# Activations queued ahead of mask and weight tile 1, these in quarters, and the first norm's sums made by ones matmuls of full width

**Profile.** How to read it: one execution, slowest core, us unless ns; L and a number is a source line. 1 busy time by engine, 2 the same in 40 slices (tenths; PEclk the granted TensorE clock), 3 DMA queues, 4 the chain that set the end, 5 groups by cost and what they waited for, 6 DMA issues and landing times.

```text
span 1050.8 us, 15289 instructions; the slowest of 8 cores (1047.2 to 1050.8 us)
## 1 busy us (share of the span) xinstructions
PE 976.6 (93%) x6666; PEld 629.5 (60%) x6666; DVE 436.0 (41%) x475; ACT 71.7 (7%) x73; POOL 81.8 (8%) x118
## 2 busy tenths in 40 slices
PE   0636899999999999999998999999999999999998
PEld 0213466666666666666665666666666666666665
DVE  3021865556655566656634142222222222212223
ACT  1632100000000000000001000000000000000000
POOL 6000111101011100111000000000000000000000
PEclk9978999999999999999999899999999999999999
DMA  9999699889988899888646065655556545566521
GB/s 139 171 165 169 104 173 169 148 142 156 146 145 147 139 147 146 143 145 147 102 81 111 10 123 119 121 108 94 105 116 121 112 92 104 115 121 117 90 71 44
DMA packets 36691, 129.21 MB, mean 123 GB/s; under 512 B 2704, under 2 KB 3472, under 8 KB 36624
## 3 DMA queue, kind: packets, MB, share of 16 engines
q0 software_dynamic: 31008, 111.16, 66.0%
q1 hardware_dynamic: 5616, 17.07, 4.3%
HBM read 222.59 MB, written 16.78 MB: 228 GB/s over the span
## 4 chain that ended last, share of the span: by engine, by line
PE 91%; DMA 4%; another core or an unknown queue 2%; DVE 1%; POOL 1%; issue 1%; ACTq 0%; ACT 0%; DVEq 0%; POOLq 0%
PE pslot L416 85%; DMA X<-xt_in 4%; PE pstat L430 1%; PE pslot L530 1%; PE pslot L549 1%; POOL X L175 1%; PE pmisc L449 0%; PE pstat L449 0%; DVE W L268 0%; ACTq L553 0%; PE pmisc L424 0%; PE pmisc L438 0%; DVE uu__52 L305 0%; DVE tt__51 L307 0%
## 5 line engine op out<-in xcount | busy, mean ns | idle before, releaser
L416 PE MATMUL pslot<-X,W 128*128 128x342 bf16 x6144 | 924.7, 310 | 40.5 <-DMA X<-xt_in 34.0
L416 PEld LDWEIGHTS pslot<-X,W 128*128 128x128 bf16 x6144 | 598.2, 98 | 360.3 <-issue 57.4
L389 DVE SCALAR_TENSOR_TENSOR uu__52<-nbc,pslot,X 128x1024 f32<-128x1024 f32 x31 | 40.0, 1290 | 313.3 <-PE pslot L530 313.3
L305 DVE SCALAR_TENSOR_TENSOR uu__52<-nbc,pslot,X 128x1024 f32<-128x1024 f32 x32 | 41.3, 1290 | 141.7 <-PE pslot L416 141.7
L268 DVE TENSOR_TENSOR W<-W,mb 128x4096 bf16<-128x4096 bf16 x32 | 73.4, 2294 | 9.0 <-DVE mb L265 5.4
L235 ACT ACTIVATE sq<-X 128x1024 bf16<-128x1024 bf16 x32 | 33.8, 1057 | 419.2 <-DVE X L309 419.2
L205 POOL DMA_DIRECT2D W<-w_in x32 | 22.8, 714 | 454.2 <-PE pslot L530 399.1
L253 DVE TENSOR_TENSOR MK<-MK 128x2048 bf16<-128x2048 bf16 x32 | 39.0, 1220 | 33.2 <-DMA MK<-mk_in 33.1
L167 POOL DMA_DIRECT2D MK<-mk_in x32 | 23.1, 720 | 348.5 <-DVE ms L259 347.6
L395 DVE SCALAR_TENSOR_TENSOR X<-tt__51,bias,uu__52 128x1024 f32<-128x1024 f32 x31 | 39.8, 1285 | 5.1 <-DVE tt__51 L391 4.7
L307 DVE TENSOR_TENSOR tt__51<-pslot,rbc 128x1026 f32<-128x1026 f32 x32 | 39.3, 1227 | 3.3
(11 more groups left out here) (83 smaller groups left out, 140.1 us busy)
## 6 DMA issues: line engine op xcount, KB each, us to landing
W<-w_in POOLq DMA_DIRECT2D x64, 1024.0 KB, 12.4
MK<-mk_in POOLq DMA_DIRECT2D x32, 1024.0 KB, 11.2
yt_out<-X SPq DMA_DIRECT2D x31, 512.0 KB, 8.6
X<-xt_in POOLq DMA_DIRECT2D x16, 512.0 KB, 38.5
W<-a_in POOLq DMA_DIRECT2D x1, 1024.0 KB, 9.2
X<-b_in POOLq DMA_DIRECT2D x1, 1024.0 KB, 15.9
yt_out<-X SPq DMA_DIRECT2D x2, 171.0 KB, 2.0
yt_out<-X SPq DMA_DIRECT2D x1, 170.0 KB, 2.3
```

Of the source, the lines that this page charges most:

```text
L305: own(v.scalar_tensor_tensor(uu_[:, 0:T], nbc[:, 0:T], colsum(slot), X[:, n, 0:T], op0=ALU.mult, op1=ALU.add))
L389: own(v.scalar_tensor_tensor(uu_[:, 0:T], nbc[:, 0:T], colsum(slot), X1[:, n, 0:T], op0=ALU.mult, op1=ALU.add))
L416: ins = t.matmul(piece(slot, c), lhs(i, kt), src[:, kt, PC * c:PC * (c + 1)], start=start, stop=stop, skip_group_check=True)
```

**Timings so far.**

| what | before |
|---|---|
| median of 3 runs | 1057.59 us (1056.1 to 1097.88) |
| the profiled execution | 1052.35 us, its span 1050.8 us |
| TensorE matmuls busy | 976.6 us, 93% of the span |
| VectorE busy | 436.0 us, 41% |
| ScalarE busy | 71.7 us, 7% |
| GpSimd's load queue | 111.16 MB, 66.0% of the DMA engines' span |
| chain that ended last | PE 91%, DMA 4%, another core or an unknown queue 2% |

**Computes.**

```python
def _layernorm(x, eps=1e-5):
    m = jnp.mean(x, axis=-1, keepdims=True)
    v = jnp.var(x, axis=-1, keepdims=True)
    return (x - m) / jnp.sqrt(v + eps)

# x: (2, 4096, 4096) float32, weight and mask: (4096, 4096)
def first(data, weight, mask):
    block_mask = mask.reshape(128, 32, 128, 32).astype(jnp.float32).sum(axis=(1, 3)) > 0
    elem_mask = jnp.repeat(jnp.repeat(block_mask, 32, axis=0), 32, axis=1)
    return jnp.einsum('bsk,nk->bsn', data, weight * elem_mask)

x = x + first(_layernorm(x), weight, mask)
# second: x @ W_base.T + b_base, plus 8 LoRA experts of rank 16, of which a router picks 2 for each token
x = x + second(_layernorm(x), W_base, b_base, W_router, A, B)
```

**Patch.** GpSimd queues mask 0, weight 0 and then all 16 chunks of x; masks 1 and 2 and weights 1 and 2 come behind, each of these weights in four loads with a semaphore each. VectorE masks tiles 1 and 2 by quarters, and TensorE waits for a quarter before its first k tile of eight. The sums of x and of its squares are made with a 128 x 128 tile of ones into four banks (`pS`, `pM`, two of PSUM slot 1), so that every partition holds each token's sums; ScalarE and VectorE make the factors of them at 512 tokens each, and turn, diagonals, broadcast and copies are gone from the first norm. Block sums of mask 1 go to the third bank of slot 1, after the sums of x, and `evict1(0)` now stands before the folding of mask 2. Mask 0 is folded ahead of VectorE's work on the other constants.

```diff
-        onesb = e(nc.sbuf_tensor([128, 32], BF16))
+        onesb = e(nc.sbuf_tensor([128, 128], BF16))
...
             load_mask(0)
             load_w1(0)
-            for c in range(10):
+            for c in range(NXC):
                 load_x(c)
-            load_mask(1)
-            load_x(10)
-            load_x(11)
-            load_w1(1)
-            load_x(12)
-            load_x(13)
-            load_mask(2)
-            load_x(14)
-            load_x(15)
-            load_w1(2)
+            for n in (1, 2):
+                load_mask(n)
+                for q in range(4):
+                    g.dma_start(W[:, n, 1024 * q:1024 * (q + 1)], w1_in[n, :, 1024 * q:1024 * (q + 1)],
+                                max_dma_last_dim=8192).then_inc(sWq[n - 1][q], 16)
             for n in range(3, NT):
...
+            a.wait_ge(sS1, NT)
+            for h, bank in ((0, pS), (1, pM)):
+                half = slice(512 * h, 512 * (h + 1))
+                a.activation(uu_[:, half], bank[:], AF.Square, scale=1.0 / D).then_inc(sMe, 1)
+                a.activation(nbc[:, half], bank[:], AF.Copy, scale=1.0 / D).then_inc(sMe, 1)
+            for h in range(2):
+                half = slice(512 * h, 512 * (h + 1))
+                a.wait_ge(sV1, h + 1)
+                a.activation(rbc[:, half], tt_[:, half], AF.Sqrt, bias=eps[:]).then_inc(sD1, 1)
...
+            def mask_quarters(n):
+                v.wait_ge(sBd, n + 1)
+                if n == 2:
+                    v.wait_ge(sMk, 1)
+                own(v.tensor_single_scalar(mb[:, n % 2, :], (psl[1][:, 1024:1152] if n == 1 else pM[:, 0:128]),
+                                           0.0, op=ALU.is_gt))
+                mbn = mb[:, n % 2, :].rearrange("p (k j) -> p k j", j=4)
+                for q in range(4):
+                    v.wait_ge(sWq[n - 1][q], 16)
+                    w4 = W[:, n, 1024 * q:1024 * (q + 1)].rearrange("p (k r j) -> p k r j", k=8, j=4)
+                    v.tensor_tensor(w4, w4, mbn[:, 8 * q:8 * (q + 1)].unsqueeze(2).broadcast_to([128, 8, 32, 4]),
+                                    op=ALU.mult).then_inc(sMq, 1)
...
+            def first_norm_variance():
+                for h in range(2):
+                    half = slice(512 * h, 512 * (h + 1))
+                    v.wait_ge(sMe, 2 * h + 1)
+                    v.scalar_tensor_tensor(tt_[:, half], psl[1][:, 512 * h:512 * (h + 1)], 1.0 / D, uu_[:, half],
+                                           op0=ALU.mult, op1=ALU.subtract).then_inc(sV1, 1)
+
+            def first_norm_factors():
+                for h in range(2):
+                    half = slice(512 * h, 512 * (h + 1))
+                    v.wait_ge(sD1, h + 1)
+                    own(v.reciprocal(rbc[:, half], rbc[:, half]))
+                    v.wait_ge(sMe, 2 * h + 2)
+                    own(v.scalar_tensor_tensor(nbc[:, half], nbc[:, half], -1.0, rbc[:, half],
+                                               op0=ALU.mult, op1=ALU.mult))
...
+            v.memset(X[:, :, T:TC], 1.0)
+            own(v.memset(X1[:, :, T:TC], 1.0))
+            v.wait_ge(sBdl, 16)
+            v.tensor_copy(bdb[:], bdf[:]).then_inc(sIni, 1)
+            reduce_mask(0)
+            mask_weights(0)
             v.wait_ge(sCst, N_CST)
             v.tensor_copy(idb[:], idf[:])
-            v.tensor_copy(bdb[:], bdf[:])
-            v.wait_ge(sWr, 16)
             own(v.tensor_copy(wrs[:, :, 0:8], wr32[:].rearrange("p (k c) -> p k c", c=8)))
             v.tensor_reduce(wsum[:], wrs[:, :, 0:8].rearrange("p k c -> p c k"), axis=AX.X,
                             op=ALU.add).then_inc(sIni, 1)
-            reduce_mask(0)
-            mask_weights(0)
+            first_norm_variance()
             reduce_mask(1)
-            mask_weights(1)
-            v.wait_ge(sS1, NT)
-            v.tensor_copy(ssb[0], pS[:]).then_inc(sSc, 1)
-            stats(0)
-            copy_halves(0)
-            own(v.memset(X1[:, :, T:TC], 1.0))
+            mask_quarters(1)
+            first_norm_factors()
+            evict1(0)
             reduce_mask(2)
             for n in range(1, NT + 1):
-                evict1(n - 1)
-                if n + 1 < NT:
+                if n >= 2:
+                    evict1(n - 1)
+                if n == 1:
+                    mask_quarters(2)
+                elif n + 1 < NT:
                     mask_weights(n + 1)
                 if n + 2 < NT:
                     reduce_mask(n + 2)
...
+            def x_stats(kt):
+                for q, bank in enumerate((pS[:], pM[:], psl[1][:, 0:512], psl[1][:, 512:1024])):
+                    mov = X[:, kt, 512 * q:512 * (q + 1)] if q < 2 else sq[:, kt % 2, 512 * (q - 2):512 * (q - 1)]
+                    ins = t.matmul(bank, onesb[:], mov, start=(kt == 0), stop=(kt == NT - 1), skip_group_check=True)
+                return ins
...
-                if c == 11:
-                    block_sums(1)
                 if c >= 1:
                     for kt in (2 * c - 2, 2 * c - 1):
                         t.wait_ge(sSq, kt + 1)
-                        stat4(onesb[:], X, kt % 2, kt, kt == 0, False).then_inc(sS1, 1)
+                        x_stats(kt).then_inc(sS1, 1)
             for kt in (NT - 2, NT - 1):
                 t.wait_ge(sSq, kt + 1)
-                stat4(onesb[:], X, kt % 2, kt, False, kt == NT - 1).then_inc(sS1, 1)
+                x_stats(kt).then_inc(sS1, 1)
+            block_sums(1)
+            t.wait_ge(sV1, 2)
 
             for n in range(1, NT):
                 slot = n % 2
-                t.wait_ge(sMk, n + 1)
+                if n >= 3:
+                    t.wait_ge(sMk, n - 1)
                 if n >= 2:
                     t.wait_ge(sEv, n - 1)
                 for kt in range(NT):
+                    if n < 3 and kt % 8 == 0:
+                        t.wait_ge(sMq, 4 * (n - 1) + kt // 8 + 1)
                     ins = mm3(slot, n, kt, X, kt == 0, kt == NT - 1)
-                    if n == 1 and kt == 6:
-                        turn_stats(0)
-                    if n == 1 and kt == 16:
-                        broadcast(0)
-                    if n == 1 and kt == 24:
-                        t.wait_ge(sCv, 2)
+                    if n == 1 and kt == 27:
+                        t.wait_ge(sMe, 4)
                         block_sums(2)
```

More of the change, by code:

```diff
@@ L72, in build_core_program @@
         pM = e(nc.psum_tensor("pmisc", [128, 512], F32))
-        x1flat = X1[:].rearrange("p a c -> p (a c)")
         xflat = X[:].rearrange("p a c -> p (a c)")
-        ln1f = x1flat[:, 16 * TC:16 * TC + 8192].bitcast(F32)
         ln2f = xflat[:, 0:8192].bitcast(F32)
-        ssb = [ln1f[:, 0:512], ln2f[:, 0:512]]
-        dg = [ln1f[:, 1024:3072], ln2f[:, 1024:3072]]
+        ssb = ln2f[:, 0:512]
+        dg = ln2f[:, 1024:3072]
         bp = xflat[:, 8192:8192 + D]
@@ L95, in build_core_program @@
         sCst = e(nc.semaphore("consts_landed"))
-        sWr = e(nc.semaphore("router_weights_landed"))
+        sBdl = e(nc.semaphore("block_pattern_landed"))
         sX = [e(nc.semaphore(f"x_chunk{c}_landed")) for c in range(NXC)]
@@ L99, in build_core_program @@
         sW = [e(nc.semaphore(f"weight_slot{i}_landed")) for i in range(NWB)]
+        sWq = [[e(nc.semaphore(f"weight_tile{n}_quarter{q}_landed")) for q in range(4)] for n in (1, 2)]
         sBp = e(nc.semaphore("lora_b_landed"))
@@ L105, in build_core_program @@
         sMk = e(nc.semaphore("weight_tile_masked"))
+        sMq = e(nc.semaphore("weight_quarter_masked"))
         sSq = e(nc.semaphore("x_squares_ready"))
         sS1 = e(nc.semaphore("x_stats_matmuls_done"))
+        sMe = e(nc.semaphore("x_mean_squares_ready"))
+        sV1 = e(nc.semaphore("x_variance_ready"))
+        sD1 = e(nc.semaphore("x_deviation_ready"))
         sSc = e(nc.semaphore("stats_copied"))
@@ L145, in colsum, with w_landed @@
             return psl[slot][:, 1024 + 340:1024 + 341]
+        def w_landed(i):
+            return 16 * (i // NWB + (0 if i % NWB in (1, 2) else 1))
         def prog_sync(y):
-            y.dma_start(bdf[:], bd_in).then_inc(sCst, 16)
+            y.dma_start(bdf[:], bd_in).then_inc(sBdl, 16)
             y.dma_start(idf[:], idf_in).then_inc(sCst, 16)
@@ L151, in prog_sync @@
             y.dma_start(bias[:], bias_in).then_inc(sCst, 16)
-            y.dma_start(wr32[:], wr_in).then_inc(sWr, 16)
+            y.dma_start(wr32[:], wr_in).then_inc(sCst, 16)
             for n in range(NT - 1):
@@ L215, in prog_scalar, with deviation, copy_halves @@
                 a.activation(sq[:, kt % 2, :], X[:, kt, 0:T], AF.Square).then_inc(sSq, 1)
-            def deviation(r):
-                a.wait_ge(sVr, r + 1)
+            def deviation():
+                a.wait_ge(sVr, 1)
                 a.activation(sd_t, var_t, AF.Sqrt, bias=eps[:]).then_inc(sSd, 1)
-            def copy_halves(r):
-                a.wait_ge(sBc, 4 * r + 1)
+            def copy_halves():
+                a.wait_ge(sBc, 1)
```

(87 more changed lines are left out.)

**Estimate beforehand.** The prediction took the load queue to bound the kernel up to about 110 us; with x ahead, tile 2 ends near 117 us instead of 133.5, gaining 16 to 17 us, so it forecast 1040 us, range 1034 to 1048.

**After the run.** Faster: a run takes 1.6% less time than it did.

The changed kernel takes 1039.84 us, the median of four runs (1039.5 to 1040.07); the kernel before took 1057.34 us beside it. The ratio is 0.9838 with a 95% interval of 0.9819 to 0.9857. A few executions of a program run with cores of one die at a lower granted clock and take longer (one of the four before, 1097.88 us; without it the median is 1057.09 us), so the ratios and the medians of the experiments leave them out.

The account below looks back on a forecast made before the run.

Parts of the forecast that it names:

- 16 to 17 us of gain: Whole kernel: tile 2 ends near 117 us instead of 133.5, and later tiles keep TensorE's own pace.
- The main cause was the one named: Early stage: up to about 110 us the load queue, not TensorE, bounds the kernel; x's last chunk lands at 89.86 us.
- Sums can't run side by side; a chunk takes 2.7 us against 3.15 us of loading; TensorE just keeps up: Sums while x arrives: eight matmuls of 512 columns take about 1.8 us, a chunk 2.7; TensorE ends near 76 us.
- The way to a slower kernel, TensorE at its lower clock while x arrives: Sums of x: a chunk takes over 5 us, x ends near 105 us, time about 1066 us; slower by over 2%: 0.04.
- The load queue was put at 6.3 us a MB: Early loads: at 6.3 us per MB, x is complete at 71 us, mask 2 at 90 and mask 3 at 102.5.
- Tile 1 was to start at 82.5 us: Output tile 1: starts near 82.5 us, after mask 1's folding (about 3.3 us), block sums and its first quarter.
- The factors were put at 3 to 7 us: First norm: the wide factors, estimated at 3 to 7 us, and the first eviction hold back mask 2.
- Tile 2 was to start at 97 to 101 us: Output tile 2: starts at 97 to 101 us, held back by factors and first eviction; before, at 118.39 us.
- The block sums of mask 3 were to come at 106 us: Inside output tile 2: mask 3 lands at 102.5 us and its block sums wait until 106 us.
- Tile 2 was to end near 117 us: Output tile 2: ends near 117 us; before, it began at 118.39 and needed some 15 us, to 133.5.

**Why the prediction came out right, and where its sum was off.**

The prediction said 1040 us, 16 to 17 us of gain, and the kernel takes 1039.84 us. The main cause was the one named: the kernel before was bound early on by the arrival of x and by the path from there to output tile 2, and both parts of the change are needed to shorten it. The last place early on where TensorE depends on another engine or a load is the matmul that sums mask 3 over partitions (the block sums of mask 3, inside output tile 2); it came at 124.01 us before and at 112.13 us after, 11.9 us of the 12.6 us between the two profiled spans.

- **The early x is the main cause, and alone it brings half of the gain.** The first matmul on the last chunk of x moved from 89.79 to 73.09 us. With only the order of the queue changed, the kernel before went from 1055.4 to 1047.55 us. Half is lost because mask 1 and weight 1 then land last: tile 1 starts 7.4 us earlier, not 18.
- **The full-width sums bring the other half, but only behind an early x.** Put alone into the kernel before, they gave 1053.44 us for 1055.4, and the median core was 1.35 us slower. Both together gave 1039.34 us (weights 1 and 2 loaded whole), 16.1 us less, where the two parts alone add up to 9.8 us; by the median core both together gave 13.3 us and the parts alone 6.3 and -1.35. The reason is in the start of tile 1. The longer sums end some 3 us later; with x late this and the variance stand right before tile 1 (100.86 us for 94.81), with x early they fall into the wait for mask 1 and weight 1 and cost nothing. What they save, the turn and broadcast on TensorE and VectorE's work between them, is kept in both cases: from the start of tile 1 to the block sums of mask 3 it takes 29.2 us before, 25.3 with the sums alone, 23.7 with both and whole weights, against 32.0 with the order alone.
- **"Sums can't run side by side; a chunk takes 2.7 us against 3.15 us of loading; TensorE just keeps up": held.** From the third chunk on TensorE waits for x between 0 and 1.2 us a chunk in the changed kernel, and the last sums are done near 78 us, where the prediction had 76.
- **The way to a slower kernel, TensorE at its lower clock while x arrives, did not occur.** The granted clock was 1.00 from 30 to 80 us in the changed kernel; before, where TensorE waited up to 7.8 us for a chunk, it was 0.90 down to 0.59 from 50 to 90 us. With x ahead but the old, shorter sums it was 0.84 from 40 to 50 us and 0.52 from 60 to 70, so it was with the longer sums that the engine kept the higher of the two levels (2.4 GHz). The clock did fall later, to 0.50 inside the waits of 5.9 us (to 84.17 us) and 3.9 us (to 103.65 us); the 39 matmuls behind the second, the last 12 of tile 1 and the first 27 of tile 2, took 8.57 us, where 36 at full level take 5.28. The prediction had no term for this.
- **The steps between were put too short.** The load queue was put at 6.3 us a MB; with the reciprocals left out, x was complete near 71.8 us and mask 3, five loads of 1 MB behind it, at 106.7 us, so 34.9 / 5 = 7.0 us from one landing to the next. (The queue moved 162 GB/s in this time, 5.65 MB for the 5.24 MB of the five loads, so a part of the difference is bytes of later loads that were moved before mask 3 had landed.) Tile 1 was to start at 82.5 us and started at 85.84 us: the sums end 2 us later than expected, and VectorE folds mask 1 only behind the variance, from 80.65 us on. The factors were put at 3 to 7 us and take 8.6 us, of which the two reciprocals are 6.7 us. Tile 2 was to start at 97 to 101 us and starts near 106, since mask 2 is folded only from 100.06 us on. The block sums of mask 3 were to come at 106 us and come at 112.13. Tile 2 was to end near 117 us, and ends near 123 us (118.17 us, and 33 matmuls of 0.147 us). The gain read from the trace is thus 12 us, and the prediction had 16 to 17.
- **That the number was right to 0.2 us is luck in part.** The steps give 1057.59 less 16 to 17, so about 1041 us, and by the trace their gain is 4 to 5 us too long. The gain was taken off the median of 1057.59 us, while the profiled run of the kernel before took 1052.35 us. In eleven further runs of it the median core had a span of 1050.15 us and the slowest one of 1053.8 us (medians over the runs): the slowest core lies 0.3 to 5.6 us behind the median one of its run, mostly at a lower mean clock (0.972 to 0.981) than the rest (about 0.98). In the changed kernel these two are 1036.6 and 1038.3 us, and the slowest core lies 0.9 to 2.3 us behind. So of the measured 17.2 us (1057.09 to 1039.84 us) 13.5 are the gain of the median core, about 2 that the slowest core stands out less, and 1.7 that the kernel before took 1057.09 us beside the result and 1055.4 us later. The last two were in no step of the prediction. In the profiled executions the cores differ by 3.1 us (before) and 3.2 us (after) at the block sums of mask 3 and run alike from there on, so their spread comes from the early stage. That idle stretches at a wavering clock are behind it is argued, not shown: the full-width sums alone, which keep TensorE busy while x arrives, bring the two nearly together (slowest 1051.9, median 1051.5), though the path is not shorter.
- **The load queue's idle time was a sign, not the cause.** Before, it moved 66 GB/s from 104 to 118 us, now 165. With mask 2 folded early in the kernel before it moved 169 GB/s there, and the kernel took 1049.63 us, 10 us more than the changed one. With the order alone it moved as much over the first 140 us as in the changed kernel (160 and 159 GB/s), and the kernel took 1047.55 us.
- **What bounds the changed kernel now.** Two chains are nearly level at the block sums of mask 3: VectorE's (variance, fold, masking, reciprocals, eviction, fold) and the load of mask 3. With the reciprocals left out the second took over, and the kernel stayed at 1040.8 us: the block sums of mask 3 came 1.8 us earlier, and 36 matmuls behind a wait of 5.6 us took 7.86 us for 5.28. The first eviction also stands in VectorE's chain ahead of mask 2 (3.9 us, 96.19 to 100.06 us); to put it behind was not tried with the early x. From 104 to 118 us the queue wrote 165 GB/s of bf16, so it read 330 GB/s of float32 (an estimate: twice the bytes written); over ten microseconds of the first 180 the profiled slowest cores show up to 177 GB/s written, 354 read. The Trainium skill, "DMA: Bandwidth & Descriptors", section "Specifications", gives about 358 GB/s as the HBM limit of one core; the traces agree for this early stage, in which all cores load and stay a little below it. It is no ceiling for a single core: with the reciprocals left out one core wrote 190 GB/s from 370 to 380 us, so read 380, while the others wrote 121 to 160. The quarters of weights 1 and 2 made no difference (1039.34 us with whole ones).

**What to carry to other kernels.**

Two changes that shorten one path can be worth more together than apart, when the cost of one falls into a gap that the other opens: try both alone and both together before judging either. When loads are reordered, write down when each load behind the moved one lands and what starts on it, as here x was complete 18 us earlier with the order alone, and tile 1 started only 7.4 us earlier because mask 1 and weight 1 landed last. An idle stretch of TensorE costs its own length and then the slow matmuls behind it, so a step that takes 3.3 us out of a path may give 5, as the early folding of mask 2 did, and one that only moves the wait may give nothing, as the reciprocals left out and the quarters did.

**What the runs showed of the hardware.**

- A reciprocal on VectorE, 128 x 512 float32, takes 3.35 us; a multiplication in its place takes 0.42 us and an operation on two tensors of this size 0.69 us. Against 0.20 us for 8 elements that is (3.35 - 0.20) / 504 = 6.3 ns for each further element of a partition. The Trainium skill, "VectorE: DVE Perf Modes", section "First, the fixed hardware budget", says that it is an iterated division with a repeat count of 8. It gives no time for it; the trace agrees in that the operation is far slower than the others, 8 times the multiplication and 4.8 times the operation on two tensors. The reciprocals of 8 elements in the kernel before gave no warning of this.
- The first 21 to 39 matmuls of 342 columns behind an idle stretch of 3.2 to 5.6 us take 0.21 to 0.25 us each on average, instead of 0.147: 8.57 us for 39 in the changed kernel (idle 3.9 us), 7.86 for 36 with the reciprocals left out (5.6 us), 5.01 for 21 with the order alone (5.3 us), 5.78 for 27 in the kernel before (3.2 us). Behind an idle stretch of 1.5 us, with mask 2 folded early, 27 took 4.13 us, 0.153 each.
- At the same work the slowest core of a run lies 0.3 to 5.6 us behind the median one in the kernel before, 0.9 to 2.3 us in the changed kernel.
